# Another order of the table's sum, warm-up ahead of the patch products, roundings on ScalarE, and scores of eight heads in four tiles of TensorE

**Profile.** How to read it: one execution, slowest core, us unless ns; L and a number is a source line. 1 busy time by engine, 2 the same in 40 slices (tenths; PEclk the granted TensorE clock), 3 DMA queues, 4 the chain that set the end, 5 groups by cost and what they waited for, 6 DMA issues and landing times.

```text
span 712.0 us, 9310 instructions; the slowest of 8 cores (705.7 to 712.0 us)
## 1 busy us (share of the span) xinstructions
PE 563.1 (79%) x3455; PEld 431.4 (61%) x3455; DVE 481.1 (68%) x872; ACT 286.3 (40%) x581; POOL 119.9 (17%) x144
## 2 busy tenths in 40 slices
PE   2336579517998799899766688998899999988996
PEld 2213368313476799855555434996457845678995
DVE  1187793426858999756799975124588546589995
ACT  0342772542047365248455411112223331563651
POOL 0000000002420000034366612000244205100000
PEclk9756679958999999999865589999889989998999
DMA  8992799799500344500000000377000000004200
GB/s 224 313 337 106 236 334 343 253 322 332 221 1 2 118 148 142 215 0 1 0 1 0 1 0 0 107 260 256 1 1 2 1 1 1 1 1 156 78 1 15
DMA packets 9391, 80.64 MB, mean 113 GB/s; under 512 B 1281, under 2 KB 1826, under 8 KB 2466
## 3 DMA queue, kind: packets, MB, share of 16 engines
q1 hardware_dynamic: 9346, 80.04, 33.2%
HBM read 79.80 MB, written 0.23 MB: 112 GB/s over the span
## 4 chain that ended last, share of the span: by engine, by line
PE 37%; DVE 34%; issue 11%; ACT 6%; DMA 5%; POOL 4%; SPq 1%; DVEq 1%; ACTq 1%; PEldq 0%; POOLq 0%; PEld 0%
DMA slot<-in_wte 5%; PE bank L298 5%; PE bank L930 4%; DVE arena L2348 4%; PE bank L1606 4%; DVE wide L1707 4%; DVE arena L2366 3%; PE bank L1572 3%; DVE split_mem L1709 3%; DVE split_mem L1530 3%; ACT slot L455 2%; DVE split_mem L1537 2%; DVE split_mem L1708 2%; PE bank L1840 2%; POOL arena L583 2%
## 5 line engine op out<-in xcount | busy, mean ns | idle before, releaser
L298 PE MATMUL bank<-resident 128*128 128x512 bf16 (+1 forms) x405 | 110.5, 410 | 40.2 <-DVE arena L2366 19.9
L298 PEld LDWEIGHTS bank<-resident 128*128 128x128 bf16 x405 | 38.8, 104 | 93.4 <-issue 19.0
L1606 PE MATMUL bank<-split_mem 128*128 128x304 f32 x480 | 78.3, 314 | 13.6 <-DVE split_mem L1537 11.0
L1606 PEld LDWEIGHTS bank<-split_mem 128*128 128x128 f32 x480 | 72.3, 198 | 16.2 <-DVE split_mem L1537 12.8
L1572 PE MATMUL bank<-split_mem 128*128 128x304 f32 x480 | 76.7, 308 | 1.0 <-ACT wide L1644 1.0
L1572 PEld LDWEIGHTS bank<-split_mem 128*128 128x128 f32 x480 | 70.7, 193 | 2.2 <-ACT wide L1644 1.5
L455 ACT ACTIVATE slot<-slot 128x896 f32<-128x896 f32 x48 | 45.0, 938 | 21.8 <-DMA slot<-in_wte 20.2
L476 DVE TENSOR_REDUCE wte_parts<-slot 128x3 f32<-128x2688 f32 x11 | 32.4, 2951 | 16.4 <-DMA slot<-in_wte 16.2
L1709 DVE TENSOR_TENSOR split_mem<-wide,split_mem 128x608 fp32r<-128x608 f32 x48 | 38.0, 793 | 1.7
L1707 DVE TENSOR_TENSOR wide<-wide,bank 128x608 f32<-128x608 f32 x48 | 37.5, 780 | 0.4 <-PE bank L1594 0.4
L2088 POOL TENSOR_TENSOR arena<-arena 128x608 f32<-128x608 f32 x24 | 33.0, 1375 | 26.1 <-DVE arena L2366 26.1
(11 more groups left out here) (361 smaller groups left out, 1174.3 us busy)
## 6 DMA issues: line engine op xcount, KB each, us to landing
slot<-in_wte SPq DMA_DIRECT2D x27, 1344.0 KB, 13.7
slot<-in_experts SPq DMA_DIRECT2D x24, 1344.0 KB, 6.5
late<-in_late SPq DMA_DIRECT2D x1, 3168.0 KB, 29.8
late<-in_wo SPq DMA_DIRECT2D x1, 1728.0 KB, 21.9
slot<-in_wte SPq DMA_DIRECT2D x3, 448.0 KB, 13.5
rest<-in_rest SPq DMA_DIRECT2D x1, 1281.0 KB, 16.7
arena<-in_patches SPq DMA_DIRECT2D x1, 912.0 KB
arena<-in_w_emb SPq DMA_DIRECT2D x1, 576.0 KB
```

The costliest lines, as they stand in the source:

```text
L298: nc.tensor.matmul(bank[:, b, first:], constants[:, 0:P], constants[:, first:], start=True, stop=True)
L1606: last = nc.tensor.matmul(bank[:, y, 0:TOKENS], r32(w2[:, f, own:own + P]), r32(x), start=(e == 0 and f == 0 and i in (0, 3)), stop=(e == ...
```

**Timings so far.**

| what | value |
|---|---|
| time, median of 3 runs | 715.07 us (714.53 to 717.73) |
| profiled execution: its time, span of its slowest core | 713.78 us, 712.0 us |
| spans of the 8 cores | 705.7 to 712.0 us |
| busy: TensorE, VectorE, ScalarE, GpSimd | 563.1, 481.1, 286.3, 119.9 us |
| stretch 0 to 170 us (layer 0 with the table) | DMA rate mostly 330 to 350 GB/s, with holes |
| stretch 219 to 302 us (dense experts, layer 1) | TensorE busy 75.4, VectorE 74.7, ScalarE 41.4 us |
| stretch 499 to 570 us (eight-head attention, layer 3) | TensorE 67.4, VectorE 49.2, ScalarE 21.4, GpSimd 26.5 us |
| stretch 620 to 708 us (dense experts, layer 3) | TensorE busy 79.9, VectorE 78.6, ScalarE 44.6 us |
| VectorE's rounding of hidden values, 128x608, 48 times | 477 ns each |

**Task.**

```python
# layer 0: tokens and attention
tok = einsum('bnd,de->bne', patches, W_emb) + b_emb        # then cls rows and positions
avg_wte = mean(wte, axis=0)                                # table of 50257 rows of 192
Q = xn[:, None] * W_qk[None, :, None, :]
attn = softmax(causal(Q @ Q^T / sqrt(E)))                  # 12 heads
Vv = xn[:, None] - avg_wte
out = (attn @ Vv) / arange(1, S + 1);  out = concat_heads(out) @ W_o.T

# layers 1 and 3: every expert computed for every token, weighed by the top two gates
for e in range(8):                                         # hidden 768, width 192
    he = gelu(t @ w1[e].T + b1[e])
    out += cw[:, e:e+1] * (he @ w2[e].T + b2[e])

# layer 3: attention with 8 heads of 24, cut in three parts of 8
q3, q4, q5 = split(q);  k3, k4, k5 = split(k);  v3, v4, v5 = split(v)
x3 = attn(q4, [k3, k4], [v3, v4])
x4 = attn(q5, [k3, k5], [v3, v5])
x5 = attn(q5, [k4, k5], [v4, v5])
out = concat(x3, x4, x5) @ w_proj.T + b_proj
```

**Change tried.** Five things are changed.

- The table: VectorE sums 12 chunks and ScalarE 15 (of 27 whole ones), before 11 and 16, in another order; ScalarE takes its pieces at other places, none between the layer norms, three more before its second exponential and nine in a row ahead of the first output. The projection weights (1728 KB) are sent behind the second chunk, before behind the first.
- The patch products: 20 matmuls on zeros run ahead of them.
- The dense experts: of the three pairs of hidden tiles of each expert, ScalarE rounds two, before none. VectorE subtracts the weights' high parts while ScalarE rounds.
- The eight-head attention: queries and keys are projected as four groups of 128 rows, before five of 64. A score matmul contracts over rows 0 to 63 or 64 to 127, so that two images times two parts fall in four quarters of the array. The masked keys are two of 128 rows, before three of 64.
- Constants and weights are laid out for that.

```diff
--- before.py
+++ after.py
@@ -69,9 +69,11 @@
 MAGIC = 12582912.0
 CREDITS = 2
 WTE_WARMED = 12
+ROUNDED_BY_ACT = 2
 WTE_LAST = WTE_CH - 1
-WTE_ON_DVE = (4, 6, 8, 10, 14, 15, 16, 18, 21, 23, 25)
-WTE_DVE_OPEN, WTE_DVE_PAIRS, WTE_DVE_ATTENTION = 1, 4, 8
+WTE_ON_DVE = (4, 8, 10, 12, 14, 15, 17, 18, 20, 22, 24, 26)
+WTE_DVE_OPEN, WTE_DVE_PAIRS, WTE_DVE_ATTENTION = 1, 4, 10
+PATCH_WARMED = 20
 GAP = 32
 
 
@@ -118,11 +120,12 @@
 
 
 KBD_BASE = {"L1": PAIRS - 1, "L3": 2 * PAIRS - 2, "L3f": 3 * PAIRS - 3}
-PJ_BASE = {"L1": 0, "L3": 8, "L3f": 13}
+PJ_BASE = {"L1": 0, "L3": 8, "L3f": 12}
 
 HALVES = [(0, 1), (0, 2), (1, 2)]
 QUERY = [0, 1, 1]
-PJ_BANK = [0, 1, 2, 3, 6]
+PJ_BANK = [0, 1, 2, 3]
+KEYS_OF = [(0, 0), (0, 1), (1, 1)]
 
 
 TURNING = [False, True, True, True, True, True, True, True, False, True, True]
@@ -233,7 +236,7 @@
                   "patch_taken pj_sum pj_taken qk_ready kbd_ready scores_ready shifted exped sum_taken "
                   "probs_ready turned_probs probs_in tokens_copied tokens_split v_sum v_in o_sum o_taken "
                   "wo_sum wo_taken h_sum h_ready gates_in gates_turned gates_copied gate_spread second_sum acc_in back_sum "
-                  "final ...
+                  "final zeroed ... hid_gated hid_rounded ...
                   "logit_sum logit_in logit_turned routed exp_in exp_out choice_sum keep_turned mixed quant "
                   "in_sum in_taken z_gate conv_out conv_gate x_ready low_sum low_copied low_in dt_high dt_split dt_sum dt_gate k2_sum k2_in dx_ready dx_squared dx_sum "
                   "norm_in norm_out factor_in factor_spread w_ready q_split q_sum q_in lists_turned lists_in lists_spread squares_spread v_expanded a_in scanned weighed reduced z_ready").split()
@@ -390,7 +393,8 @@
 
         def patch_dve(dve, ch):
             ch.step(nc.vector.memset(rows_b[0:1, :], 0.0))
-            for x in (logits_T, mean_var, h, kept, staged):
+            nc.vector.memset(staged[:, :], 0.0).then_inc(cnt("zeroed").sem, 1)
+            for x in (logits_T, mean_var, h, kept):
                 ch.step(nc.vector.memset(x[:, :], 0.0))
             ch.step(nc.vector.memset(x_split[:, :, :], 0.0))
             ch.step(nc.vector.memset(wte_parts[:, :, WTE_CH + 1:], 0.0))
@@ -405,6 +409,10 @@
 
 
         def patch_pe(pe):
+            zeros = staged[:, 0:2 * P].bitcast(BF16)
+            pe.wait_ge(cnt("zeroed").sem, cnt("zeroed").done(0))
+            for _ in range(PATCH_WARMED):
+                nc.tensor.matmul(bank[:, BANKS - 1, :], zeros[:, 0:P], zeros, start=True, stop=True)
             pe.wait_ge(load_early, 16 * EARLY_LOADS)
             pe.wait_ge(cnt("rows_ready").sem, cnt("rows_ready").done(0))
             summed = cnt("patch_sum")
@@ -428,7 +436,7 @@
                     sp.dma_start(slot[n % SLOTS][:, :], source).then_inc(slot_loaded[n % SLOTS], 16)
                 if n == 1:
                     sp.dma_start(wte_tail[:, :], t_in["wte_rest"]).then_inc(load_tail, 16)
-                if n == 0:
+                if n == 1:
                     sp.dma_start(layer0.wo.rearrange("p n e -> p (n e)"), t_in["wo0"]).then_inc(load_wo, 16)
                 if n == WTE_CH:
                     sp.wait_ge(cnt("wo_taken").sem, cnt("wo_taken").done(1))
@@ -1091,6 +1099,7 @@
                     u = g * PAIRS
                     exp(u, 0)
                     value(u, 0)
+                    table.take(3)
                     exp(u + 1, 1)
 
 
@@ -1111,29 +1120,30 @@
                             table.take(1)
                         if p:
                             take(u + p - 1, p - 1, g)
+                        if p == 2:
                             table.take(1)
                         if p + 1 < PAIRS:
                             value(u + p + 1, (p + 1) % 2)
-                            table.take(2)
-                    table.take(2)
+                            table.take(1)
+                    table.take(9)
                     output(g, 0)
                     take(u + PAIRS - 1, PAIRS - 1, g)
                     table.take(3)
                     output(g, 1)
 
                 copy(0)
-                table.take(3)
+                table.take(6)
                 open_(0)
-                table.take(1)
+                table.take(2)
                 group(0)
 
 
         class Parts8:
             def __init__(self):
                 c = Carve()
-                self.qk = c(KF, 5, GPAD)
+                self.qk = c(P, 4, GPAD)
                 self.copies = c(KD, KT, GI, 3, SEQ)
-                self.kbd = [c(KF, 2, 3, NH3, SEQ) for _ in range(2)]
+                self.kbd = [c(P, 2, 2, NH3, SEQ) for _ in range(2)]
                 self.s = [c(P, 2, NH3, SEQ) for _ in range(AHEAD)]
                 self.p = [c(P, 2, NH3 + 1, SEQ) for _ in range(2)]
                 self.peak2, self.total2 = ([c(P, 2, NH3) for _ in range(AHEAD)] for _ in range(2))
@@ -1146,8 +1156,8 @@
 
 
             def spread_keys(self, ops, p, img):
-                at, shape = (2 * p + img) * SEQ, [KF, 3, NH3, SEQ]
-                return ops.tensor_tensor(self.kbd[p % 2][:, img], self.qk[:, 2:5, at:at + SEQ].unsqueeze(2).broadcast_to(shape),
+                at, shape = (2 * p + img) * SEQ, [P, 2, NH3, SEQ]
+                return ops.tensor_tensor(self.kbd[p % 2][:, img], self.qk[:, 2:4, at:at + SEQ].unsqueeze(2).broadcast_to(shape),
                                          const("hmask8").unsqueeze(1).unsqueeze(3).broadcast_to(shape), ALU.mult)
 
             def prepare(self, ch):
@@ -1208,9 +1218,10 @@
                     wait_apart(pe, shifted.sem, shifted.freed(w))
                     for img in range(2):
                         at = (2 * p + img) * SEQ
-                        for half, part in enumerate(HALVES[j]):
-                            last = nc.tensor.matmul(bank[img * SLOT:(img + 1) * SLOT, 2 * b + half, 0:NH3 * SEQ], self.qk[:, QUERY[j], at:at + SLOT],
-                                                    self.kbd[p % 2][:, img, part].rearrange("p h t -> p (h t)"), start=True, stop=True)
+                        for half, keys in enumerate(KEYS_OF[j]):
+                            own = slice(half * KF, (half + 1) * KF)
+                            last = nc.tensor.matmul(bank[img * SLOT:(img + 1) * SLOT, 2 * b + half, 0:NH3 * SEQ], self.qk[own, QUERY[j], at:at + SLOT],
+                                                    self.kbd[p % 2][own, img, keys].rearrange("p h t -> p (h t)"), start=True, stop=True)
                     last.then_inc(scored.sem, 1)
 
 
@@ -1220,7 +1231,7 @@
                         for m in range(KT):
                             last = nc.tensor.matmul(bank[0:G3, 6, img * DIM:(img + 1) * DIM],
                                                     self.copies[:, m, 2 * p + img].rearrange("p c t -> p (c t)"),
-                                                    self.w[:, m, 5 * KF:8 * KF], start=(m == 0), stop=(m == KT - 1))
+                                                    self.w[:, m, 4 * P:4 * P + 3 * KF], start=(m == 0), stop=(m == KT - 1))
                     last.then_inc(v_sum.sem, 1)
 
 
@@ -1254,11 +1265,9 @@
 
                 def project(g):
                     wait_apart(pe, shifted.sem, shifted.done(3 * PAIRS * g - 1))
-                    for n in range(5):
-                        if n == 4:
-                            wait_apart(pe, v_in.sem, v_in.done(PAIRS * g - 1))
+                    for n in range(4):
                         for kk in range(KT):
-                            last = nc.tensor.matmul(bank[0:KF, PJ_BANK[n], 0:GT], self.w[:, kk, n * KF:(n + 1) * KF], xT[:, kk, g * GT:(g + 1) * GT],
+                            last = nc.tensor.matmul(bank[:, PJ_BANK[n], 0:GT], self.w[:, kk, n * P:(n + 1) * P], xT[:, kk, g * GT:(g + 1) * GT],
                                                     start=(kk == 0), stop=(kk == KT - 1))
                         last.then_inc(pj.sem, 1)
 
@@ -1336,10 +1345,10 @@
 
 
                 def take(g):
-                    for n in range(5):
-                        dve.wait_ge(pj.sem, pj.done(5 * g + n))
-                        nc.vector.tensor_copy(self.qk[:, n, 0:GT], bank[0:KF, PJ_BANK[n], 0:GT]).then_inc(pj_taken.sem, 1)
-                    dve.wait_ge(pj_taken.sem, pj_taken.done(5 * g + 4))
+                    for n in range(4):
+                        dve.wait_ge(pj.sem, pj.done(4 * g + n))
+                        nc.vector.tensor_copy(self.qk[:, n, 0:GT], bank[:, PJ_BANK[n], 0:GT]).then_inc(pj_taken.sem, 1)
+                    dve.wait_ge(pj_taken.sem, pj_taken.done(4 * g + 3))
                     dve.sem_inc(qk.sem, 1)
 
 
@@ -1501,6 +1510,7 @@
                 self.h_sum, self.h_ready = cnt("h_sum", self.H0), cnt("h_ready", EXTRA["h_ready"] + self.H0)
                 self.second_sum, self.gate_spread = cnt("second_sum", self.E0), cnt("gate_spread", self.E0)
                 self.hid_split = cnt("hid_split", self.E0 * FT // 2)
```

(33 more changed lines are left out.)

**Predicted.** Different bounds where the change acts: the table's stream up to 157 us, VectorE in the dense stages, a chain with score steps in the eight-head attention. 715 - 13 - 7 - 4 = 691 us, range 681 to 703.

**Effect.** The kernel now needs 4.4% less time.

| | before | changed |
|---|---|---|
| time, median | 715.07 us (3 runs, 714.53 to 717.73) | 684.84 us (4 runs, 681.6 to 685.12) |
| ratio of the means, 95% interval | | 0.9557 (0.9512 to 0.9603) |
| profiled execution: slowest core's span | 712.0 us | 683.3 us |
| busy: TensorE, VectorE, ScalarE | 563.1, 481.1, 286.3 us | 547.0, 465.6, 302.4 us |

A fourth run of the kernel before fell in a slower state of the chip, with 746.92 us, and only fast runs are compared here. The change took 30.2 us off. To see where, each core's span was cut at the square roots that ScalarE computes for the layer norms; every norm has one, so they stand at the same places of the program in both traces. For each square root the median of the eight cores' times was taken, and a stretch of the table is the difference between two such medians, so that the stretches add up to the middle core's span.

A forecast was written before the change was run, and what follows sets the result against it.

The forecast's parts named there:

- the table: Up to 157 us: the chunk stream binds; an earlier sixth chunk shrinks its holes to 5 to 8 us; 13 us saved.
- the eight-head attention: Score step of 2.23 us, about three times in the chain, halves side by side; with shorter projection and copies 4 us.
- the dense stages: Two 477 ns roundings leave VectorE, TensorE binds: 0.75 us less for some five experts in each of two stages, 7 us.
- the earlier start: Attention of the table part: second chunk ahead of the projection, 5 us before 30.09, pays back the output's wait.
- The attention's outputs behind nine pieces in a row: Table part: the attention's output waits a few us for ScalarE's nine pieces, paid back by the earlier start.
- the ends: Dense stages: the ends of the stages, included in the 7 us without a size of their own.
- The patch products: At the start of the kernel: said not to be last there; no saving of their own given.
- What would have made it slower: ScalarE's nine pieces hold the attention's outputs beyond the stream's gain and late roundings stall both dense stages: 720 us, slower 0.03.

**Why the prediction was right, and where two of its terms were too small.**

The forecast was 691 us for 715, from 13 us for the table, 7 us for the two dense expert stages and 4 us for the eight-head attention. Measured were 684.84 us for 715.07. All three mechanisms were there, but the forecast saving of 24 us was 6 too small: the first term was a little too large, the other two were half of what they should have been. Between the same points of both traces (medians of eight cores) the table's part lost 11.7 us, the dense stages 7.2 and 6.8, the eight-head attention 8.6, everything else 0.2.

**The main cause** is that three waits became short: the table's transfers stand still for 9.3 us and not for 20.3, because a late slot is freed sooner, TensorE is no longer paced by VectorE in the dense stages, and the eight-head attention opens without a wait that had lowered TensorE's clock. None of the three dominates.

**The table: the size was near, 11.7 us for the 13 forecast, but the start did more than it was given.** The step was that the stream of chunks sets the end, and that a sixth chunk summed 20 us earlier closes its long hole. The last chunk landed at 145.60 us for 156.44, 10.8 us earlier, and the holes shrank by 11.0. With the old order of the chunks both holes opened again and the table's end came 13.4 us later. The holes themselves were mis-sized on both sides: the long one lacked 14.9 us by the rates of its three slices, where 13.5 were read, and 9.3 us stayed, where 5 to 8 were allowed. The forecast took the whole 13 us from the holes and set the earlier start (the second chunk ahead of the projection weights) only against a wait of the attention's output. That wait was off the path, and the start was worth more: the first norm came 6.1 us earlier, and with the weights sent ahead of the second chunk again that was lost, the holes grew from 9.3 to 14.6 us and the table's end came 6.6 us later. So the two parts of this step are not a sum. With the old order of chunks under the weights' new place, three pieces between two layer norms waited 6.93 us for the chunk that the weights delayed, and the end was no earlier than in the kernel before (162.1 us for 160.4 and 162.7). The forecast did not see that the removal of those three pieces is what makes the earlier start pay.

**The attention's outputs behind nine pieces in a row: the wait came, the price did not.** ScalarE did wait there for chunks (5.89 and 10.10 us), and the first output came at 116.58 us behind them. But the attention's last output was made at 133.71 us, and the last chunk landed at 145.60: the wait was off the path.

**The dense stages: mechanism right, 14.0 us for the 7 forecast.** The step was that VectorE needs 9.12 us for an expert and TensorE 8.34, that two roundings of 477 ns leave VectorE, and that this gives 0.75 us for five experts a stage; with 7 us in all nothing was left for the ends. With the roundings put back on VectorE each stage took 5.7 us more, its period was 9.12 us again, and TensorE waited 7.5 us for it in the first stage, changed 3.8 and before 7.0. That run shows 11.4 of the 14.0 us. The mis-sized term is the ends. TensorE's first output products of the second and the sixth expert, the kernel before and then the changed one:

```profile
244.60 2.78 PE L1606 MATMUL bank<-split_mem 128*128 128x304 f32 x10 [3.13 <-DVE split_mem L1537]
...
281.07 1.66 PE L1606 MATMUL bank<-split_mem 128*128 128x304 f32 x10 [0.40 <-DVE split_mem L1537]
```

```profile
232.60 1.66 PE L1616 MATMUL bank<-split_mem 128*128 128x304 f32 x10 [0.62 <-DVE split_mem L1547]
...
266.56 1.55 PE L1616 MATMUL bank<-split_mem 128*128 128x304 f32 x10
```

These four experts took 36.47 us and then 33.96, so the steady middle gave 2.5 us, or 0.63 for each; TensorE needs 8.47 us for an expert, as one more matmul of 0.14 us stands between the groups. What the forecast left out are 2.4 us ahead of the middle, where the longest wait for VectorE was (3.13 us, changed 0.62), and 2.4 behind it. Nearly all of the latter is the last expert:

```profile
295.96 5.98 PE L1606 MATMUL bank<-split_mem 128*128 128x304 f32 x30 [2.00 <-DVE split_mem L1537]
```

and in the changed kernel:

```profile
280.64 4.42 PE L1616 MATMUL bank<-split_mem 128*128 128x304 f32 x30 [1.30 <-DVE split_mem L1547]
```

Thirty matmuls took 5.98 us behind a wait of 2.00 us, at the lower clock, and 4.42 behind one of 1.30. The slow matmuls behind the long wait at the start (2.78 us for ten, elsewhere 1.55) cost nothing in the end, because VectorE ran on beside them, its weight subtractions in the chain at 239.51, 248.62 and 257.74 us, and had fed TensorE the rest in time. Against the gain stands the very first output product, which came 13.4 us behind the first expert's first matmuls, before 12.3. The reason is the new order: VectorE's weight subtraction of 1.74 us now stands between the gate's product and the low part that TensorE waits for; ScalarE was idle for 0.75 us when the first rounding reached it. Of the 1.6 us of the first stage that stayed with the roundings back on VectorE, the new order gave 1.2, by the time to the second expert's first output product (16.56 us before, 15.36 in that run, 14.19 changed). The rest lies in the clock behind the last wait, which fell on four of eight cores in that run and on all eight in the kernel before. The 1.1 us of the second stage were not traced.

**The eight-head attention: half the cause was missing, 8.6 us for the 4 forecast.** The step was that score units side by side in the array take half the time, and that the rest is the shorter projection and copies. With all scores made from two quarters of the array a unit took 1.25 us for 0.74, and the stage took 71.9 us for 69.2 on the cores at full clock, 2.7 more. The Trainium skill, TensorEngine Tiling (Array Packing), section Theoretical Speedup, gives up to a factor of 2 for a contraction of at most 64 rows; the trace agrees within that bound, with 1.69. The forecast had read 2.23 us as the price of a score unit. It was a unit at the lower clock, and the chain of waits held two of them, beside two of 1.25 and 1.21: on that core the granted clock was 0.79 of 2.4 GHz over the opening, and the same eight records took 2.30 us there and 1.25 us ahead of and behind it. What the engine had done before is in the trace: it had been idle for 1.75 us, while VectorE wrote the masked keys. The Trainium skill, TensorE: Matmul & The Clock Gate, section Part 1: The HAM clock gate, says that the array runs at 1.2 GHz after idling and at 2.4 GHz when busy; the pair of 2.30 and 1.25 us agrees. The kernel before, with nothing changed but seven more matmuls on constants in that idle time, took 712.48 us for 715.55 and 74.0 us for this stage, not 78.5. So 4.4 us of the old stage were the clock, as much as the whole forecast term. In the changed kernel the masked keys take 2.51 us for 3.65 and the idle time is 0.72 us; the granted clock was 1.00 over the opening of its slowest core. Cores at full clock thus went from 74.0 to 69.2 us: 2.7 us by the quarters and 2.1 that are left, which is what the projection (copies done 1.0 us earlier) and the keys (1.1 us shorter) make together; that remainder is argued from the traces and was not measured by itself. The middle core gained less than the sum, because in the changed kernel a later wait for GpSimd grew from 1.18 to 1.98 us and some cores fell to the lower clock behind it, up to 70.8 us for the stage.

**The patch products: right.** They were said not to be last. Without the 20 matmuls ahead of them the first norm came at 26.5 us, with them at 26.0.

**What would have made it slower did not happen.** The forecast named 720 us for late roundings that stall TensorE and nine pieces that hold the attention. TensorE's waits for VectorE in the first dense stage fell from 7.0 to 3.8 us, roundings included.

**What to carry to other kernels.**

Where a stream runs through a few slots in the order of one queue, look for the one chunk whose slot is freed last, not for the sum of the work: one chunk taken piece by piece between other steps stopped the stream for 14.9 us. When a transfer is put behind another one, find everything that waits for what now lands later; here a better place for it was worth 6.6 us with one order of the sums and nothing that could be told from the scatter with the old one. Before a row's duration goes into a sum, divide it by the same row elsewhere: 2.30 us beside 1.25 us for the same eight matmuls says that the clock, and so the idle time ahead, is the price, and a few matmuls on constants can bring half of a gain (4.4 of 8.6 us here) without any new layout. And look at the waits that a faster step brings behind it: here one grew from 1.18 to 1.98 us.

**What the runs showed of the hardware.**

- An idle time of 1.75 us on TensorE was followed by the lower clock on seven cores and not on the eighth, in one execution of the same program; with 0.24 or 0.72 us in its place all of the cores' first three units ran at full clock.
- A wait of 2.0 us ahead of the last thirty matmuls of a dense stage was followed by the lower clock on all eight cores in layer 1 of the kernel before and on three of eight in layer 3 (5.98 us, the others 4.43). With 1.30 us in its place the thirty took 4.42.
- An idle time of 1.98 us ahead of the fourth score unit was followed by the lower clock on core 1 and not on core 2 of the changed kernel: 1.29 and 0.74 us for the same unit.
- Score matmuls in four quarters of the array took 0.74 us per unit for 1.25 us in two, a factor of 1.69.
